# A tokenizer with centred convolution weights, the norm of the taps folded behind the key and value products, and a sum of the patches on GpSimd

### What does this kernel compute?

```python
pe = jax.lax.conv_general_dilated(pixel_values, conv_w, (PS, PS), 'VALID', ...)
grid = pe.reshape(b, C, h, CS, h, CS)
red = grid.mean(axis=(3, 5)).reshape(b, C, hw).transpose(0, 2, 1)
win = grid.transpose(0, 2, 4, 3, 5, 1).reshape(b, hw, N, C)
q = _ln(red, la_ln_q_g, la_ln_q_b) @ la_wq
q = q.reshape(b, hw, H8, DH).transpose(0, 2, 1, 3)
kv = _ln(win, la_ln_kv_g, la_ln_kv_b) @ la_wkv
kv = kv.reshape(b, hw, N, 2, H8, DH).transpose(3, 0, 4, 1, 2, 5)
k_, v_ = (kv[0], kv[1])
attn = jax.nn.softmax(jnp.einsum('bhnd,bhnkd->bhnk', q * scale, k_), axis=-1)
agg = jnp.einsum('bhnk,bhnkd->bhnd', attn, v_)
agg = agg.transpose(0, 2, 1, 3).reshape(b, hw, C)
local_out = red + agg @ la_proj_w + la_proj_b
```

### Which lines change?

The convolution weights lose their mean over channels before use, so the convolution puts out centred tokens, and the mean products and the centring fall away. The variance is formed with tokens on the partitions, one number for each token. The gain goes into the key and value weights; the factor 1/sqrt(variance) is applied by VectorE and ScalarE as they read the products; the shift goes into one term for the scores and one for the values. The first four products of keys and values stand ahead of the queries. The mean that the windows lost is needed again in `red`: GpSimd sums the patches of each window, in pieces of one row tile, and one product with the weights' mean gives it back. The low parts of GpSimd are cut into such pieces too, and lie in another buffer.

```diff
+        taps2 = view(BIG, CT * NP, KCT, CHUNK)
+        kv_g = view(SCR, 4096, CT, 2 * C)
+        kb_q = view(SCR, 5120, 2, C)
+        sc_b = view(SCR, 5632, 2, H8)
+        v_bias = view(SCR, 5648, CT)
+        conv_mean = view(SCR, 7144, KCT)
...
@@ -644,10 +658,11 @@
                 def conv(j):
                     n = min(CHUNK, NP - j * CHUNK)
                     if j == 0:
+                        pe.wait_ge(S["tok_w_set"], 1)
                         pe.wait_ge(S["patches_in_0"], 16 * KCT)
                     else:
                         pe.wait_ge(S["w_lo"], j + 1)
-                        hi, lo = patch_hi(j), patch_part(PAT_R, j)
+                        hi, lo = patch_hi(j), patch_lo(j)
...
-                def stat(kind, j, src, signal):
-                    n = min(CHUNK, NP - j * CHUNK)
-                    o = take((kind, j), signal)
-                    pe.wait_ge(*emptied((kind, j)))
-                    for k in range(CT):
-                        ins = pe.matmul(o[:, 0:n], sm("inv256").to_broadcast([P, P]), src[:, k, j * CHUNK:j * CHUNK + n],
-                                        start=(k == 0), stop=(k == CT - 1))
-                    ins.then_inc(*fills((kind, j)))
-
                 def window(k, t):
 
-                    pe.wait_ge(S["w_xn"], k * NW // CHUNK + 1)
                     o = take(("kv", k, t), "v_copied")
                     pe.wait_ge(*emptied(("kv", k, t)))
                     at = k * NW + t * P
-                    ins = product(o[:, :], xn_all[:, :, at:at + P], 0, P, w["la_wkv"], CT)
+                    ins = product(o[:, :], pe_all[:, :, at:at + P], 0, P, kv_g, CT)
                     ins.then_inc(*fills(("kv", k, t)))
 
-                def mean(j):
-
-                    pe.wait_ge(S["pe0_copied"], j + 1)
-                    pe.wait_ge(S["pe1_copied"], j + 1)
-                    stat("wmean", j, pe_all, "w_xc")
-
                 def variance(j):
 
-                    pe.wait_ge(S["w_sq"], j + 1)
-                    stat("wvar", j, sq_all, "w_logvar")
+                    pe.wait_ge(S["w_sum"], j + 1)
+                    o = take(("wvar", j), "w_logvar")
+                    pe.wait_ge(*emptied(("wvar", j)))
+                    for i in range(min(CHUNK, NP - j * CHUNK) // P):
+                        at = j * CHUNK + i * P
+                        ins = pe.matmul(o[:, i:i + 1], sq_all[:, 0, at:at + P], sm("inv256"), start=True, stop=True)
+                    ins.then_inc(*fills(("wvar", j)))
 
                 for j in range(NCH):
                     conv(j)
-                    if j >= 1:
-                        mean(j - 1)
-                    if 2 <= j < NCH - 1:
+                    if j >= 2:
                         variance(j - 2)
-                mean(NCH - 1)
-                norm_mean("red", red, NW, "red")
-                variance(NCH - 3)
-                norm_var("red", sq[:, :, 0:NW], NW)
-                variance(NCH - 2)
                 pe.wait_ge(S["tok_w_in"], 16)
                 pe.wait_ge(S["ln_out"], 1)
                 o = take("gq", "gq_read")
@@ -712,17 +709,41 @@
                 for m in range(CT):
                     ins = product(o[:, m:m + 1], w["ga_wq"], m * P, (m + 1) * P, clsn, CT)
                 ins.then_inc(*fills("gq"))
+                variance(NCH - 2)
+                pe.wait_ge(S["pe0_copied"], NCH)
+                pe.wait_ge(S["pe1_copied"], NCH)
+                pe.wait_ge(S["tok_w_set"], 2)
+                window(0, 0)
+                window(1, 0)
+                norm_var("red", sq[:, :, 0:NW], NW)
+                variance(NCH - 1)
+                o = take("bkv", "tok_w_set", count=3)
+                pe.wait_ge(*emptied("bkv"))
+                shift = view(SM, SMALL["la_ln_kv_b"][0], CT, 1)
+                product(o[:, 0:C], shift.to_broadcast([P, CT, P]), 0, P, w["la_wkv"][:, :, 0:C], CT)
+                for m in range(CT):
+                    ins = product(o[:, C + m:C + m + 1], w["la_wkv"], C + m * P, C + (m + 1) * P, shift, CT)
+                ins.then_inc(*fills("bkv"))
+                window(2, 0)
+                window(3, 0)
                 pe.wait_ge(S["ln_out"], 2)
                 o = take("q", "q_copied")
                 pe.wait_ge(*emptied("q"))
                 for t in range(2):
                     ins = product(o[:, t * C:(t + 1) * C], redn[:, :, t * P:(t + 1) * P], 0, P, w["la_wq"], CT)
                 ins.then_inc(*fills("q"))
-                variance(NCH - 1)
-                for k in range(TAPS):
+                for k in range(4, TAPS):
                     window(k, 0)
                 for k in range(TAPS):
                     window(k, 1)
...
+                o = take("tapmean", "lo", count=1)
+                pe.wait_ge(*emptied("tapmean"))
+                pe.wait_ge(S["taps_summed"], 1)
+                for k in range(KCT):
+                    r = min(P, KC - k * P)
+                    ins = pe.matmul(o[:, 0:NW], conv_mean[0:r, k:k + 1].to_broadcast([r, P]), taps2[0:r, k, 0:NW],
+                                    start=(k == 0), stop=(k == KCT - 1))
+                ins.then_inc(*fills("tapmean"))
...
-                norm("cls", z[:, :, 0:2], 2, cls2, "ga_ln_q_g", "ga_ln_q_b")
+                centred_out("cls", z[:, :, 0:2], 2)
+                conv_w = view(WTOK, 0, KCT, C)
+                dve.wait_ge(S["conv_w_in"], 16)
+                reduce(conv_mean, conv_w, ALU.add).then_inc(*did())
+                dve.wait_ge(*did.latest())
+                ts(conv_mean, conv_mean, 1.0 / C, None, ALU.mult).then_inc(*did())
+                dve.wait_ge(*did.latest())
+                for k in range(KCT):
+                    ts(conv_w[:, k], conv_w[:, k], conv_mean[:, k:k + 1], None, ALU.subtract)\
+                        .then_inc(*did("tok_w_set" if k == KCT - 1 else None))
+                scaled("cls", xc[:, :, 0:2], 2, cls2, "ga_ln_q_g", "ga_ln_q_b")
...
-                def centred(j):
+                def squares_summed(j):
 
                     n, c = chunk(j)
-                    dve.wait_ge(*filled(("wmean", j)))
-                    o = result(("wmean", j))
-                    tt(xn_all[:, :, c], pe_all[:, :, c], over(o[:, 0:n], CT), ALU.subtract).then_inc(*did("w_xc"))
+                    dve.wait_ge(S["w_sq"], j + 1)
+                    tt(sq_all[:, 0, c], sq_all[:, 0, c], sq_all[:, 1, c], ALU.add).then_inc(*did("w_sum"))
...
-                def normed(j):
-
-                    n, c = chunk(j)
-                    dve.wait_ge(S["w_rstd"], j + 1)
-                    dve.wait_ge(S["w_sq"], j + 1)
-                    for m in range(CT):
-                        stt(xn_all[:, m, c], xn_all[:, m, c], sm("la_ln_kv_g", m), w_rs[:, 0:n], ALU.mult,
-                            ALU.mult).then_inc(*did())
-                    dve.wait_ge(*did.latest())
-                    for m in range(CT):
-                        ts(xn_all[:, m, c], xn_all[:, m, c], sm("la_ln_kv_b", m), None, ALU.add)\
-                            .then_inc(*did("w_xn" if m == CT - 1 else None))
-
                 for j in range(NCH):
                     if j >= 1:
                         gather(j - 1)
+                    if j == NCH - 1:
+                        dve.wait_ge(S["tok_w_in"], 16)
+                        kv = weight(WTOK, W_TOK, "la_wkv")
+                        for m in range(CT):
+                            ts(kv_g[:, m], kv[:, m], sm("la_ln_kv_g", m), None, ALU.mult)\
+                                .then_inc(*did("tok_w_set" if m == CT - 1 else None))
                     n, c = chunk(j)
                     dve.wait_ge(*filled(("conv", j, 0)))
                     copy(pe_all[:, 0, c], result(("conv", j, 0))[:, 0:n]).then_inc(*did("pe0_copied"))
                     if j == NCH - 1:
                         gather(j)
                         dve.wait_ge(*did.latest())
-                        ts(red, red, 1.0 / TAPS, None, ALU.mult).then_inc(*did("red"))
+                        ts(xc[:, :, 0:NW], red, 1.0 / TAPS, None, ALU.mult).then_inc(*did("ln_xc"))
                     if j >= 1:
-                        centred(j - 1)
-                    if 2 <= j < NCH - 1:
-                        normed(j - 2)
-                centred_out("red", red, NW)
-                centred(NCH - 1)
-                dve.wait_ge(S["tok_w_in"], 16)
+                        squares_summed(j - 1)
+                squares_summed(NCH - 1)
...
-                for j in range(NCH - 3, NCH):
-                    normed(j)
                 dve.wait_ge(*filled("gq"))
...
-                for m in range(CT):
-                    ts(xc[:, m, 0:NW], xc[:, m, 0:NW], bias_c[:, m], None, ALU.add).then_inc(*did())
                 dve.wait_ge(S["q_copied"], 1)
+                dve.wait_ge(*filled("bkv"))
+                o = result("bkv")
+                tt(kb_q, q_w, over(o[:, 0:C], 2), ALU.mult).then_inc(*did())
+                copy(v_bias, o[:, C:C + CT]).then_inc(*did("tok_w_set"))
```

(116 more changed lines are left out.)

1 line of the change is left out of this document (removed).

### What did one profiled run look like?

How to read it: one execution, slowest core, us unless ns; L and a number is a source line. 1 busy time by engine, 2 the same in 40 slices (tenths; PEclk the granted TensorE clock), 3 DMA queues, 4 the chain that set the end, 5 groups by cost and what they waited for, 6 DMA issues and landing times.

```text
span 573.9 us, 7512 instructions
## 1 busy us (share of the span) xinstructions
PE 510.5 (89%) x2850; PEld 397.3 (69%) x2854; DVE 374.6 (65%) x677; ACT 257.3 (45%) x457; POOL 137.8 (24%) x93
## 2 busy tenths in 40 slices
PE   3999999788889798799998979999886998999995
PEld 2666644774445355699998968696754786999995
DVE  1366779355898785686876864878355684765564
ACT  2352422127999471165553342344444625644421
POOL 0270000001478666156670004600000040000000
PEclk9999999899999799799999997999988998999998
DMA  8940000016000008910004000000394000000000
GB/s 295 300 170 0 1 2 0 0 37 294 1 0 1 1 0 326 409 62 1 0 2 148 1 0 1 1 2 1 109 438 198 1 1 1 1 0 1 1 1 23
DMA packets 5683, 40.60 MB, mean 71 GB/s; under 512 B 596, under 2 KB 1632, under 8 KB 4368
## 3 DMA queue, kind: packets, MB, share of 16 engines
q1 hardware_dynamic: 5648, 40.13, 18.0%
HBM read 39.80 MB, written 0.33 MB: 70 GB/s over the span
## 4 chain that ended last, share of the span: by engine, by line
PE 64%; DVE 17%; ACT 8%; issue 5%; POOL 4%; DMA 1%; POOLq 0%; DVEq 0%; SPq 0%; ACTq 0%
PE bank L554 19%; PE bank L583 8%; PE bank L585 8%; PE bank L584 8%; PE bank L846 3%; DVE SCR L1404 2%; POOL SCR L2727 2%; PE bank L663 2%; PE bank L611 2%; ACT SCR L2376 1%; PE bank L673 1%; PE bank L736 1%; POOL BIG L2727 1%; PE bank L1150 1%; DMA WTOK<-in_w_tok 1%
## 5 line engine op out<-in xcount | busy, mean ns | idle before, releaser
L2747 POOL TENSOR_TENSOR BIG_R<-BIG,WTOK_R 128x768 fp32r<-128x768 f32 x24 | 45.8, 1929 | 40.8 <-ACT WTOK_R L2324 31.1
L554 PE MATMUL bank<-H,PAT 128*128 128x160 f32 (+1 forms) x256 | 37.8, 304 | 2.5 <-issue 1.2
L583 PE MATMUL bank<-PAT_R,BIG_R 128*128 128x320 f32 x128 | 39.6, 309 | 0.0
L554 PEld LDWEIGHTS bank<-H,PAT 128*128 128x128 f32 (+1 forms) x256 | 35.0, 189 | 5.5 <-issue 3.4
L583 PE MATMUL bank<-WTOK_R,BIG_R 128*128 128x320 f32 x96 | 31.5, 329 | 0.4 <-DVE SCR L1770 0.4
L554 PE MATMUL bank<-WTOK,BIG 128*128 128x512 f32 x72 | 31.1, 592 | 0.0
L846 PE MATMUL bank<-SCR,SM 128*128 128x512 f32 (+1 forms) x66 | 27.9, 547 | 3.5 <-POOL SCR L2727 2.3
L585 PE MATMUL bank<-WTOK_R 128*128 128x320 f32 x96 | 30.6, 319 | 0.0
L584 PE MATMUL bank<-WTOK_R 128*128 128x320 f32 x96 | 30.6, 319 | 0.0
L1695 DVE TENSOR_TENSOR SCR<-SCR,bank 128x1280 f32<-128x1280 f32 x18 | 26.0, 1484 | 7.0 <-PE bank L829 7.0
L2376 ACT ACTIVATE SCR<-PAT 128x640 f32<-128x640 f32 x36 | 26.6, 826 | 6.8 <-PE bank L846 6.7
(11 more groups left out here) (424 smaller groups left out, 1384.4 us busy)
## 6 DMA issues: line engine op xcount, KB each, us to landing
BIG<-in_w_exp SPq DMA_DIRECT2D x2, 4608.0 KB, 13.6
BIG<-in_w_fh SPq DMA_DIRECT2D x2, 4096.0 KB, 22.9
PAT<-in_patches SPq DMA_DIRECT2D x16, 256.0 KB
PAT<-in_w_l SPq DMA_DIRECT2D x1, 4096.0 KB, 18.6
WTOK<-in_w_tok SPq DMA_DIRECT2D x1, 2304.0 KB, 15.2
PAT<-in_w_l SPq DMA_DIRECT2D x1, 2192.0 KB, 8.5
WMAM<-in_w_mam SPq DMA_DIRECT2D x1, 2048.0 KB, 18.1
WTOK<-in_w_f SPq DMA_DIRECT2D x1, 2048.0 KB, 8.0
```

Of the source, the lines that this page charges most:

```text
L554: ins = pe.matmul(out, w[:, k, m0:m1], x[:, k] if xs is None else xs(k), start=(k == 0), stop=(k == tiles - 1))
L583: pe.matmul(out, wl, x, start=(first and k == 0), stop=False)
L2747: pool.tensor_tensor(BIG_R[:, c], BIG[:, c], exact(exp_hi[e % 2][:, at:at + PART]), ALU.subtract).then_inc(*did("w_lo"))
```

### How long did it take before?

| | before |
|---|---|
| time, median of 3 runs | 575.0 us (573.35 to 575.13) |
| time of the profiled execution | 575.73 us |
| its span | 573.9 us |
| TensorE busy | 510.5 us (89%) |
| VectorE busy | 374.6 us (65%) |
| ScalarE busy | 257.3 us (45%) |
| GpSimd busy | 137.8 us (24%) |
| mean granted clock of TensorE | 0.967 |

### Did it help?

Run time went up by 0.59%.

The changed kernel takes 577.41 us (median of 20 runs, 574.56 to 580.63), the kernel before 574.26 us (20 runs). The ratio is 1.0059 with a 95% interval of 1.0041 to 1.0078: slower by 0.6%, 3.2 us between the medians. Ratios leave out runs over 1.5% longer than the fastest of their kernel; only the kernel of experiment 6 had such runs, three of twelve. The profiled executions have spans of 575.7 us after and 573.9 us before, and the difference lies ahead of the tokenizer's end: the product of the weighted values ends at 111.1 us in place of 108.9, and what follows takes 464.6 us in place of 465.0. Not all of these 2.2 us are shown to be the change's: 1.2 us are there at the end of the first convolution chunk (22.6 us in place of 21.4), whose length differs from trace to trace, 10.5 to 11.7 us in the nine traces that have the changed convolution.

A forecast was written before the change was run, and what follows sets the result against it. TensorE was taken to bound the kernel until the first half's nine products are out, then VectorE; 7 us gained less 3 us lost gives 4 us, 575.0 - 4 = 571.0 us, range 565.5 to 576.5 us.

The forecast's parts named there:

- the nine products done near 77 us: First half's key and value products on TensorE: done near 77 us instead of 83.8 us, 7 us gained.
- a rival behind the last gap: TensorE runs the weighted values' 5.93 us at a lower clock after idling; ending at 578 us; slower by over 0.3%: 0.16.
- Four products ahead of the queries: On TensorE, four of the nine key and value products can run before the queries; no separate size given.
- The wait for a bank: TensorE's remaining products wait for banks that only VectorE's first key sums free; some 3 us standing.
- The end of the convolution 4 us earlier: Centred weights drop the mean products from TensorE's chain; last convolution chunk ends some 4 us earlier.
- GpSimd's low part stays ahead: GpSimd's low part of each chunk, 4.61 and 1.74 us, precedes its convolution; not all saved means come back.
- The 3.43 us that were counted as means: Mean products of the convolution chunks in TensorE's chain, claimed at 3.43 and 1.73 us, dropped by centred weights.
- VectorE's losses: On VectorE, 2 us lost in the first softmax beside GpSimd's sums, 1 us for extra bias and scale work.
- The way to the slower side: GpSimd's sums take 32 us or more, TensorE waits for the tap mean; 578 us; slower by over 0.3%: 0.16.

The follow-up runs named there:

- experiment 6: The changed kernel without GpSimd's sums of the patches and without the product turning them into the taps' mean; 578.97 us over 12 runs, ratio 1.0024.

### Why was the prediction wrong?

The forecast was 571.0 us, 4 us faster; measured were 577.4 us, 3.2 us slower than the kernel before (0.59%).

The main cause is TensorE's clock. The change took products off TensorE that had kept it busy, and left gaps in the tokenizer: 2.6 us ahead of the fourth convolution chunk, 3.5 us of one-column products ahead of the first products of keys and values, 3.15 us ahead of the fifth. After each, TensorE ran at half its clock: seven matmuls of the fourth chunk came 0.43 us apart in place of 0.23, the two products at 57 us took 5.2 us in place of 3.4, the five at 74 us 10.6 in place of 8.6, in all some 5.2 us. The mean granted clock over 20 runs fell from 0.972 to 0.962. With ten idle products, in those gaps and ahead of the taps' mean, and the order of the work untouched, the clock was 0.971 and the kernel took 574.2 us, 3.2 us less: the whole loss against the kernel before. Between runs of one and the same kernel, 0.01 of the mean clock goes with 3.5 us (before) to 4.1 us (after), so by estimate a fall of 0.0094 makes 3.3 to 3.9 us, in agreement.

Point by point:

- **The step that failed: "the nine products done near 77 us".** They were done at 84.5 us; before, at 83.8. Of the 7.5 us missed, some 5.2 are the half clock after the three gaps. The forecast moved TensorE's work forward at full pace and priced no gap with the clock that follows it. It knew the half clock, but only as a rival behind the last gap, ahead of the weighted values, and there the product took 4.3 us, less than the 5.9 us before. The Trainium skill gives the two paces in "TensorE: Matmul & The Clock Gate", section "Wait — 56ns, not 53.3ns?": 512 columns take 426.7 ns from start to start on the cold array and 215.7 on the warm one; the convolution's matmuls, of 512 columns, came 0.43 us apart after the gap, which agrees, and 0.23 later, a little above the page's figure.
- **Four products ahead of the queries: wrong in sign.** They were to fill TensorE's time. They delayed the variance of the queries instead, from 57.6 to 62.4 us, as they stand ahead of it in TensorE's program, and kept their banks until the queries had come. The wait for a bank was forecast at 3 us and measured at 3.15. With the four behind the queries the last key product of the first half started at 79.8 us, in place of 84.5, but at a mean clock of 0.956 the kernel took 576.0 us; with its gaps filled as well it took 570.3 us, where the changed order with filled gaps, some of them in other places, took 574.2.
- **The end of the convolution 4 us earlier: mis-sized.** It ended 0.9 us earlier. That GpSimd's low part stays ahead was seen, but it was ready only at 40.8 us, and the fourth chunk had started at 40.4 before, so nothing of the first means came back, and seven matmuls at half clock cost 1.4 us more. The low part was late because its rounding on ScalarE started 2.2 us later, behind the new squares and a second chunk that ended 1.1 us later, and because GpSimd took 7.1 us for it in place of 6.3; no run put this order back. The 3.43 us that were counted as means were misread too: half of them are the variance product of the chunk before, which stays, as eight one-column products of 0.95 us.
- **VectorE's losses: right in the softmax, too small in the added work.** 2 us were forecast for the softmax beside GpSimd and 1 us for the added work. The softmax took 2.3 us more, some 0.25 us of it the added bias sum. Forming the bias terms took another 1.4 us between the queries and the first key product (71.43 to 72.82 us), while TensorE waited for the bank that this product frees. The key products grew from 0.41 to 0.47 us, 0.5 us in the second half, by their scale, not by GpSimd. The softmax's cost was in the forecast's sum, so it does not explain the miss: with the idle products it stayed, at 11.2 us in place of 8.4 before, and the loss was gone. Without the sums of GpSimd the stretch was 2.1 us shorter and the tokenizer ended 1.6 us earlier in the trace, but the kernel took 579.0 us at a mean clock of 0.956; most of the longer time lay behind the tokenizer, and its cause stays open.
- **The way to the slower side: not the one that came.** GpSimd's sums took 28.0 us (forecast 25, feared 32), and the taps' mean was out at 104.0 us, before the first weighted values at 106.8.

What remains once TensorE is kept busy and the queries go first is 570.3 us, 4.6 us faster than before. That this lies near the forecast of 571.0 us is no proof of its sum: it needed an order that the forecast held to be the worse one.

### What carries over to other kernels?

When work is taken off TensorE, look at what stands in its place: if it is a wait or a row of one-column products, the next products can run at half clock (here 5.4 us in place of 3.7 for two), and the time saved is paid back; price each gap with the stretch that follows, and look at the mean clock of many runs, not of one trace. Work hoisted to fill TensorE must not stand ahead of what the next engine waits for, since what is behind it in TensorE's program comes later (here the variance of the queries, by 4.8 us) and its banks stay taken until that engine has read them. Here GpSimd's sums cost least beside instructions of VectorE that read PSUM or reduce one operand, and most beside short ones on the path that read a tensor of SBUF and a scalar, or two tensors.

### What did the runs show of the hardware?

Nine idle products made a kernel faster by 5.8 us (576.04 to 570.27) without any other change.

TensorE lost its clock also where the records show it busy: between 53.8 and 57.3 us it had 24 one-column records and only 0.64 us of waiting, and the products after it ran at half pace; with 512-column products put between them they took 3.68 us in place of 5.38.

A tensor-by-scalar instruction of VectorE on 128 x 256 values is held up by GpSimd as one of two tensors is: two took 2.70 us beside GpSimd's pieces and 0.61 alone. Key products that read PSUM took 0.47 us in both cases.

Runs of one kernel differ by several microseconds as the clock does: the kernel before took 571.5 us at a mean clock of 0.977 and 577.0 us at 0.965. One trace can mislead by as much: behind the tokenizer, where all the kernels here are the same, the traces took 464.2 to 469.2 us.
